# Reading index words in pieces and opening accumulator banks one by one in a fused graph kernel

## The chip, the cores and the metric

One core of one Trainium2 chip runs the whole program in one launch. The metric is the device time of that launch in microseconds. The engines are named as the profile names them: PE is TensorE, DVE is VectorE, ACT is ScalarE, POOL is GpSimd, SP is SyncE, which issues transfers.

## What is computed

Four residual stages work on x of 256 rows of 512: a graph diffusion, a routed feed-forward net, a message-passing stage over edges, and a second routed feed-forward net. The change lies in the third alone. There are 4352 edges and 64 paths; a row of 512 is 16 segments of 32.

```
x1 = x_nodes[src].reshape(-1, 16, 32)
x2 = x_edges.reshape(-1, 16, 32)
i1, i2, i3 = path_indices[:, 0], path_indices[:, 1], path_indices[:, 2]
contrib  = path_coeffs[None, :, None] * x1[:, i1, :] * x2[:, i2, :]
edge_out = zeros.at[:, i3, :].add(contrib)          # 64 paths into 16 segments
out      = zeros.at[dst].add(edge_out)              # edges into 256 nodes
```

The path indices are data, so the kernel holds them in registers: up to six 4-bit segment numbers are packed into one 32-bit word of the small SBUF tile `path_w` (44 words), and an engine loads the words that it needs into its registers and takes the numbers out with register operations.

## The kernel before

The 4352 edges are 34 tiles of 128, in three blocks of 10, 14 and 10 tiles (`BLOCKS`). Within a block the 64 paths follow each other. For one path, a product of a whole block (10 or 14 tiles of 32 columns) is put into one of 12 ring slots (`slot`, `SLOTS`), and then added to the running sums of the segment that the path names. The additions are shared: the first tiles of a block (`KEPT`: 6, 6, 4) are summed by TensorE, which multiplies the product by the identity and accumulates in PSUM (banks 4 to 7 for four tiles, banks 0 and 1 for two more in blocks 0 and 1); the rest are summed by VectorE in SBUF.

The engines follow orders written out by hand and wait for each other's counts:

- VectorE (from line 815): for path p, `multiply(p + 1)`, then `add(p)`. In paths 0 to 15 of blocks 0 and 1 (`DIRECT`) the product is one scalar-tensor-tensor instruction (line 838); in the others ScalarE has scaled the edge columns into the slot (line 506) and VectorE multiplies in place (line 843). An addition (line 852) waits for the count `sums` of the addition before it. At a block's start VectorE waits for the gathered rows and the cleared sums, loads its words (`load_words`, line 213: 25 words for blocks 0 and 1, 22 for block 2, all beginning at word 0) and starts the block's first product.
- TensorE (from line 1118): per block, a load of its 11 words (from word 33), a wait for all copied banks and all sums of the block before, the opening of its banks by a multiplication with zeros (line 1130), then per path one or two matmuls (lines 1135, 1138) and in blocks 0 and 1 a filler after every second path (line 1142). Between the paths of a block the sums of the block before are scattered to the nodes (`scatter`, line 1089, banks 2 and 3). Six matmuls with zeros close the banks (line 1146).
- ScalarE (from line 531): one scaling per path; between them one-hot matrices for the scatter (line 490), the copies of the closed banks to SBUF (`copy_sums`, lines 516 and 521), and for block 2 the clearing of the sums (line 538). It loads 11 words per block (from word 22). The copies of block 1 stand after `LEAD` = 9 scalings of block 2.
- POOL gathers the rows of blocks 1 and 2 by indirect transfers; those of block 2 start when the 64 products of block 0 are made. SP loads later weights as the products advance.

After block 2 its own sums are scattered, the last five tiles in three bf16 parts, and the fourth stage follows.

Of the kernel before, what the change touches and what calls it, by code (L numbers as in the profile page):

```python
# [5 lines left out]
def graph_and_experts(nc, x, src, dst, edge, gnn_w, gnn_b, diff_w, wr, br, wgate, bgate,  # L6
# [5 lines left out]
    N, D = x.shape  # L12
    H = N // P
# [4 lines left out]
    U = 32  # L18
# [27 lines left out]
    assert NS ** 6 <= 2 ** 24  # L46
    LEAD = 9
    NB = len(BLOCKS)
# [5 lines left out]
    DR = 5  # L54
    BEHIND = 14
    DIRECT = [16, 16, 0]
    SPLIT = 5
# [3 lines left out]
    with ExitStack() as ctx:  # L61
# [369 lines left out]
        def _(act):  # L431
# [77 lines left out]

            def copy_sums(b):  # L510
                if b >= 2:
                    act.wait_ge(scattered, FIRST[b - 1])
                for i, q in enumerate(sum_banks(b)):
                    act.wait_ge(block_ps, banks_before(b) + i + 1)
# [16 lines left out]
            for n in range(NP * NB):  # L531
                b, p = n // NP, n % NP
                if b == 1 and p == 0:
                    copy_sums(0)
                if b == 2 and p == 0:
                    act.wait_ge(scattered, FIRST[1])
                    for i in range(BLOCKS[b] - KEPT[b]):
                        nc.scalar.activation(rest_sums[b][:, i, :], zero_b[:, 0:1].broadcast_to([P, D]), ACT.Copy)\
                            .then_inc(cleared[b], 1)
                for m in range(DR, T - SPLIT):  # L540
                    if scattered_at(m - DR) + BEHIND == n:
                        one_hot(m)
                if not direct(b, p):
                    scale(n)
                if b == 2 and p == LEAD - 1:
                    copy_sums(1)
            for m in range(DR, T - SPLIT):
                if scattered_at(m - DR) + BEHIND >= NP * NB:
                    one_hot(m)
            copy_sums(NB - 1)  # L550

# [26 lines left out]
        def _(dve):  # L578
# [235 lines left out]
            dve.wait_ge(gathered_odd, BLOCKS[0] // 2)  # L814
            for b in range(NB):
                tiles, p0 = BLOCKS[b], NP * b
                xg, es = x1g[b % 2], rest_sums[b]
                if b == 0:
                    dve.wait_ge(gathered, copied_before(tiles))
                else:  # L820
                    dve.wait_ge(row_in[b], 16 * tiles)
                if b == 0:
                    dve.wait_ge(xn_out, 16 * H)
                if DIRECT[b]:
                    dve.wait_ge(edge_in[b], 16)
                dve.wait_ge(cleared[b], 1 if b < NB - 1 else BLOCKS[b] - KEPT[b])

                if b:
                    words = load_words(dve, 0, ROW_PATHS + -(-DIRECT[b] // 6))

                def multiply(p):

                    v = slot(p0 + p)[:, 0:tiles, :]
                    if direct(b, p):
                        if p0 + p >= SLOTS:
                            dve.wait_ge(psums, p0 + p + 1 - SLOTS)
                        i2 = single_column(words[ROW_PATHS:], p)
                        nc.vector.scalar_tensor_tensor(
                            out=v, in0=xg[:, 0:tiles, bass.ds(first_column(words, p), U)], scalar=coef_b[:, p:p + 1],
                            in1=edges[:, FIRST[b]:FIRST[b] + tiles, bass.ds(i2, U)], op0=ALU.mult, op1=ALU.mult).then_inc(mults, 1)  # L840
                        return
                    dve.wait_ge(scaled, sum(not direct(*divmod(n, NP)) for n in range(p0 + p + 1)))
                    nc.vector.tensor_tensor(v, xg[:, 0:tiles, bass.ds(first_column(words, p), U)], v, ALU.mult).then_inc(mults, 1)  # L843

                def add(p):

                    if p == 0:
                        dve.wait_ge(mults, p0 + p + 1)
                    if p0 + p:
                        dve.wait_ge(sums, p0 + p)  # L850
                    v = es[:, :, bass.ds(out_column(words, p), U)]
                    nc.vector.tensor_tensor(v, v, slot(p0 + p)[:, KEPT[b]:tiles, :], ALU.add).then_inc(sums, 1)  # L852

                multiply(0)
                for p in range(NP):
                    if p + 1 < NP:
                        multiply(p + 1)
                    add(p)

# [76 lines left out]
        def _(pe):  # L936
# [146 lines left out]
            def scatter(b, n, t):  # L1083
                if t == FIRST[b]:

# [32 lines left out]
            for b in range(NB):  # L1118
# [3 lines left out]
                scatter_at = scatter_paths(b)  # L1122
                if b:
                    pe.wait_ge(block_out, banks_before(b))
                    pe.wait_ge(sums, NP * b)
                else:
                    pe.wait_ge(gathered, copied_before(BLOCKS[0]))
                    pe.wait_ge(gathered_odd, BLOCKS[0] // 2)
                for q in sum_banks(b):
                    mm(bank[q], zero_b[:], dst_ohb[:, 0:2, :].rearrange("p t n -> p (t n)"), start=True, stop=False)  # L1130
                for p in range(NP):
                    to = single_column(words, p)
# [113 lines left out]
```

## Time and profile before

| | before |
|---|---|
| median of 3 runs (lowest to highest) | 311.01 us (309.67 to 311.88) |
| the profiled execution's own time | 310.72 us |
| its span | 308.5 us |
| PE busy | 280.8 us, 91% |
| DVE busy | 224.7 us, 73% |
| ACT busy | 135.9 us, 44% |
| mean granted TensorE clock | 0.978 |

Times within the execution count from the start of the span. "Idle before" of an instruction is the time in which its engine did nothing ahead of it, with what ended that time. Register operations and loads into registers are not counted as busy; they appear as records of an engine's queue (DVEq, PEldq, ACTq). Block 0 runs from 101 to about 145 us, block 1 to about 205, block 2 to about 252.

### The profile page before, as it was taken

Reading aid. Unit: us, or ns where it says so; the run is one execution under the profiler, and the core shown is the slowest. Engines: PE = TensorE matmul, PEld = TensorE weight load, DVE = VectorE, ACT = ScalarE, POOL = GpSimd, SP = SyncE. Lnnn points to the kernel's source line nnn. Section 1 sums busy time; section 2 is a strip of 40 time slices with the busy share of each in tenths; the row PEclk is TensorE's granted clock in tenths of the full one; section 3 lists DMA queues with packets and bytes.
Section 4 is the critical chain, followed back from the end, with each engine's and each line's share of the span. In section 5 each row is a group of like instructions: output and inputs, shape, how many; then the busy total and the mean of one; then the engine's idle time right before and its main releaser. Section 6 shows DMA issues by size and latency. Waiting matters only on the chain.

```text
span 308.5 us, 5733 instructions
## 1 busy us (share of the span) xinstructions
PE 280.8 (91%) x1722; PEld 196.8 (64%) x1728; DVE 224.7 (73%) x640; ACT 135.9 (44%) x272; POOL 38.0 (12%) x49
## 2 busy tenths in 40 slices
PE   5898899999999759999799999976999999999995
PEld 4665598886444559988476767653666664578731
DVE  5969647061358869998899999979799977455231
ACT  3200240002234039980339868496788848012220
POOL 3000040000007720001860000000000022000000
PEclk9999999999999968999999999995999999999999
DMA  6999920000005742431650000003344447000001
GB/s 224 295 405 423 453 91 0 0 3 0 34 34 166 196 117 69 138 80 60 186 146 11 2 0 4 0 19 136 116 160 137 136 129 282 0 2 2 2 0 68
DMA packets 12286, 33.38 MB, mean 108 GB/s; under 512 B 3297, under 2 KB 3298, under 8 KB 12002
## 3 DMA queue, kind: packets, MB, share of 16 engines
q1 hardware_dynamic: 10338, 26.73, 24.4%
q0 software_dynamic: 1920, 6.29, 7.2%
q8 instruction: 15, 0.25, 0.3%
q14 instruction: 13, 0.11, 0.1%
HBM read 31.97 MB, written 1.05 MB: 107 GB/s over the span
## 4 chain that ended last, share of the span: by engine, by line
PE 73%; DVE 9%; ACT 7%; issue 5%; another core or an unknown queue 4%; DVEq 1%; ACTq 1%; POOL 1%; POOLq 0%
PE psum L1135 13%; PE psum L1089 12%; PE psum L1039 9%; PE psum L1138 5%; PE psum L942 5%; PE psum L1063 4%; PE psum L1068 4%; PE psum L974 3%; PE psum L1192 2%; PE psum L1217 2%; PE psum L1211 2%; PE psum L989 2%; DVE big L852 2%; ACT big L516 2%
## 5 line engine op out<-in xcount | busy, mean ns | idle before, releaser
L1089 PE MATMUL psum<-big,dst_oh 128*128 128x512 f32 x116 | 55.6, 608 | 0.0
L506 ACT ACTIVATE prod<-edges,coef_b 128x320 f32 (+1 forms) x65 | 35.1, 586 | 19.2 <-DVE big L852 13.6
L408 POOL DMA_INDIRECT big<-xn_rows,big x24 | 27.3, 1137 | 89.2 <-DMA xn_rows<-xn 48.0
L843 DVE TENSOR_TENSOR prod<-big,prod 128x320 f32<-128x320 f32 (+1 forms) x65 | 34.0, 523 | 0.0
L1135 PE MATMUL psum<-prod,ident 128*128 128x128 f32 x160 | 31.5, 294 | 0.5 <-issue 0.2
L1089 PEld LDWEIGHTS psum<-big,dst_oh 128*128 128x128 f32 x116 | 20.7, 196 | 16.5 <-issue 16.3
L1135 PEld LDWEIGHTS psum<-prod,ident 128*128 128x128 f32 x160 | 24.5, 194 | 8.2 <-issue 7.0
L1039 PE MATMUL psum<-edges,big 128*128 128x256 f32 x128 | 28.3, 380 | 0.0
L852 DVE TENSOR_TENSOR big<-big,prod 128x128 f32 (+2 forms) x80 | 27.8, 347 | 0.2 <-DVE big L852 0.2
L1039 PEld LDWEIGHTS psum<-edges,big 128*128 128x128 f32 x128 | 24.1, 190 | 3.5 <-DVE edges L776 0.3
L506 ACT ACTIVATE xparts<-edges,coef_b 128x320 f32 (+1 forms) x41 | 22.4, 584 | 4.8 <-PE psum L1138 2.5
L843 DVE TENSOR_TENSOR xparts<-big,xparts 128x320 f32<-128x320 f32 (+1 forms) x41 | 21.3, 521 | 1.7 <-ACT prod L506 1.7
L1135 PE MATMUL psum<-xparts,ident 128*128 128x128 f32 x96 | 20.1, 307 | 2.7 <-issue 2.5
L1135 PEld LDWEIGHTS psum<-xparts,ident 128*128 128x128 f32 x96 | 15.1, 202 | 5.9 <-issue 5.3
L1138 PE MATMUL psum<-prod,ident 128*128 128x64 f32 x110 | 18.7, 253 | 0.0
L942 PE MATMUL psum<-iota_b,zero_b 128*128 128x256 bf16 x137 | 18.6, 290 | 0.0
L1142 PE MATMUL psum<-iota_b,zero_b 128*128 128x256 bf16 x64 | 17.8, 279 | 0.0
L852 DVE TENSOR_TENSOR big<-big,xparts 128x192 f32 (+2 forms) x48 | 16.8, 351 | 0.9 <-issue 0.6
L506 ACT ACTIVATE src_t<-edges,coef_b 128x320 f32 (+1 forms) x28 | 15.5, 583 | 4.1 <-PE psum L1135 3.8
L1138 PEld LDWEIGHTS psum<-prod,ident 128*128 128x128 f32 x110 | 17.2, 197 | 0.0
L506 ACT ACTIVATE xn<-edges,coef_b 128x320 f32 (+1 forms) x26 | 14.5, 588 | 4.6 <-PE psum L1138 3.8
L942 PEld LDWEIGHTS psum<-iota_b,zero_b 128*128 128x128 bf16 x137 | 14.0, 104 | 3.2 <-issue 0.7
(193 smaller groups left out, 489.0 us busy)
## 6 DMA issues: line engine op xcount, KB each, us to landing
big<-in_w SPq DMA_DIRECT2D x3, 2048.0 KB, 15.0
edges<-in_f SPq DMA_DIRECT2D x11, 512.0 KB, 3.4
edges<-in_edge SPq DMA_DIRECT2D x1, 3584.0 KB, 23.9
edges<-in_edge SPq DMA_DIRECT2D x1, 2560.0 KB, 24.1
edges<-in_edge SPq DMA_DIRECT2D x5, 512.0 KB, 3.6
edges<-in_f SPq DMA_DIRECT2D x1, 2560.0 KB, 10.2
big<-in_gnn_w SPq DMA_DIRECT2D x1, 1024.0 KB, 6.4
xs<-in_x SPq DMA_DIRECT2D x1, 512.0 KB, 4.2
```

What stands on the lines that cost most here:

```text
L408: nc.gpsimd.indirect_dma_start(out=x1g[b % 2][:, i, :], out_offset=None, in_=xn_rows, in_offset=bass.IndirectOffsetOnAxis(ap=idx_i[:, 0, F ...
L506: nc.scalar.activation(slot(n)[:, 0:BLOCKS[b], :], edges[:, FIRST[b]:FIRST[b] + BLOCKS[b], bass.ds(single_column(words[b], p), U)], ACT.Co ...
L843: nc.vector.tensor_tensor(v, xg[:, 0:tiles, bass.ds(first_column(words, p), U)], v, ALU.mult).then_inc(mults, 1)
L852: nc.vector.tensor_tensor(v, v, slot(p0 + p)[:, KEPT[b]:tiles, :], ALU.add).then_inc(sums, 1)
L942: mm(to[:, 0:N], zero_b[:], iota_b[:], start=True, stop=True)
L1039: last = mm(bank[2 + c % 4][:, n * N:(n + 1) * N], w[:, kc, c * P:(c + 1) * P], xnT[:, kc, :], start=kc == 0, stop=kc == KC - 1)
L1063: last = mm(bank[2 + h], hT[:, c, h * P:(h + 1) * P], w2_sb[:, c, :], start=c == 0, stop=c == HC - 1)
L1068: last = mm(gather_bank(t), src_t[:, h, t * P:(t + 1) * P], xparts[:, k, h, :], start=h == 0 and k == 0, stop=h == H - 1 and k == 2)
L1089: last = mm(bank[2 + h], dst_oh[:, n % DR, h * P:(h + 1) * P], tile_sums(b, t), start=n == 0, stop=False)
L1135: last = mm(path_sums(to), ident[:], product[:, 0:PT].rearrange("p t u -> p (t u)"), start=False, stop=False, skip_group_check=True)
L1138: last = mm(pair_sums(to), ident[:], product[:, PT:KEPT[b]].rearrange("p t u -> p (t u)"), start=False, stop=False, skip_group_check=True)
L1142: mm(bank[4][:, 0:N], zero_b[:], iota_b[:], start=False, stop=False, skip_group_check=True)
```

## The change

VectorE's block loop becomes one loop over all 192 paths. The first product of block b + 1 is therefore issued ahead of the last addition of block b, and its waits move into the product and the addition. The words of the next block are loaded in pieces behind additions (`WORD_PIECES`: word 0, seven words, behind path 52; word 7, seven words, behind path 58; word 22, three words, behind path 61, where the next block has direct products), and words 14 to 21 behind path 4 of the block itself (`LAST_WORDS`).

TensorE waits for one copied bank at a time, opens it, and runs two filler matmuls into bank 4 after each opening; the wait for all sums moves into the first scatter of the block before. ScalarE copies the first four banks of block 1 after 6 scalings of block 2 instead of all six after 9, and the last two after 11.

The core of the diff:

```
-    LEAD = 9
+    LEAD, REST_LEAD = 6, 11
+    WORD_PIECES = [(52, 0, 7), (58, 7, 7), (61, ROW_PATHS, 0)]
+    LAST_WORDS = (4, 14)
...
                 if b == 2 and p == LEAD - 1:
-                    copy_sums(1)
+                    copy_sums(1, 0, PT)
+                if b == 2 and p == REST_LEAD - 1:
+                    copy_sums(1, PT, 8)
...
-                if b:
-                    words = load_words(dve, 0, ROW_PATHS + -(-DIRECT[b] // 6))
...
+            def words_behind(n):
+
+                b, p = divmod(n, NP)
+                if b and p == LAST_WORDS[0]:
+                    words[b][LAST_WORDS[1]:ROW_PATHS] = load_words(dve, LAST_WORDS[1], ROW_PATHS - LAST_WORDS[1])
+                if b + 1 < NB:
+                    for at, lo, count in WORD_PIECES:
+                        if p == at and lo < ROW_PATHS:
+                            words[b + 1][lo:lo + count] = load_words(dve, lo, count)
+                        elif p == at and DIRECT[b + 1]:
+                            words[b + 1][lo:] = load_words(dve, lo, -(-DIRECT[b + 1] // 6))
...
+            multiply(0)
+            for n in range(NP * NB):
+                if n + 1 < NP * NB:
+                    multiply(n + 1)
+                add(n)
+                words_behind(n)
...
             def scatter(b, n, t):
-                if t == FIRST[b]:
+                if n == FIRST[b]:
+                    pe.wait_ge(sums, NP * (b + 1))
+                if t == FIRST[b] or n == 0:
...
-                if b:
-                    pe.wait_ge(block_out, banks_before(b))
-                    pe.wait_ge(sums, NP * b)
-                else:
+                if b == 0:
                     pe.wait_ge(gathered, copied_before(BLOCKS[0]))
                     pe.wait_ge(gathered_odd, BLOCKS[0] // 2)
-                for q in sum_banks(b):
+                for i, q in enumerate(sum_banks(b)):
+                    if b:
+                        pe.wait_ge(block_out, banks_before(b - 1) + i + 1)
                     mm(bank[q], zero_b[:], dst_ohb[:, 0:2, :].rearrange("p t n -> p (t n)"), start=True, stop=False)
+                    for _ in range(2 if b else 0):
+                        mm(bank[4][:, 0:N], zero_b[:], iota_b[:], start=False, stop=False, skip_group_check=True)
```

VectorE's instructions before, at the end of block 0 and the start of block 1 (ISA rows are the register operations that take a segment number out of a word; line 843 is a product, 852 an addition, 838 a direct product):

```order
L852 TENSOR_TENSOR big<-big,prod 128x4x32
L843 ISA [waits scaled]
L843 TENSOR_TENSOR prod<-big,prod 128x320
L852 ISA [waits sums]
L852 TENSOR_TENSOR big<-big,prod 128x4x32
L852 ISA [waits sums]
L852 TENSOR_TENSOR big<-big,prod 128x4x32
L213 TENSOR_LOAD path_w [waits cleared1,edge_in1,row_in1]
L838 ISA [waits psums]
L838 ISA
L838 SCALAR_TENSOR_TENSOR prod<-big,coef_b,edges 128x448
```

The same place in the changed kernel, where lines 854, 864 and 849 are the product, the addition and the direct product, and the load is the third piece:

```order
L215 TENSOR_LOAD path_w
L854 ISA [waits scaled]
L854 TENSOR_TENSOR prod<-big,prod 128x320
L864 ISA [waits sums]
L864 TENSOR_TENSOR big<-big,prod 128x4x32
L849 ISA [waits psums,edge_in1,row_in1]
L849 ISA
L849 SCALAR_TENSOR_TENSOR prod<-big,coef_b,edges 128x448
L864 ISA [waits sums]
L864 TENSOR_TENSOR big<-big,prod 128x4x32
```

The load of all words left the boundary, a piece stands one product earlier, and the direct product of block 1 went ahead of the last addition of block 0.

TensorE before, at the start of block 2 (line 1146 closes banks, 1130 opens them, 1135 is a path):

```order
L1146 MATMUL psum<-big,zero_b 128x512 x6
L213 TENSOR_LOAD path_w
L1130 MATMUL psum<-big,zero_b 128x512 [waits sums,block_out]
L1130 MATMUL psum<-big,zero_b 128x512 x3
L1135 ISA [waits mults]
```

And in the changed kernel (1162 closes, 1144 opens, 1146 is a filler):

```order
L1162 MATMUL psum<-big,zero_b 128x512 x6
L215 TENSOR_LOAD path_w
L1144 MATMUL psum<-big,zero_b 128x512 [waits block_out]
L1146 MATMUL psum<-iota_b,zero_b 128x256 x2
L1144 MATMUL psum<-big,zero_b 128x512 [waits block_out]
L1146 MATMUL psum<-iota_b,zero_b 128x256 x2
L1144 MATMUL psum<-big,zero_b 128x512 [waits block_out]
L1146 MATMUL psum<-iota_b,zero_b 128x256 x2
L1144 MATMUL psum<-big,zero_b 128x512 [waits block_out]
L1146 MATMUL psum<-iota_b,zero_b 128x256 x2
```

The one wait for all copies and sums became four waits for one copy each, with two fillers behind each opening; the word load still stands ahead of them.

## Rows read from the trace of the kernel before

**Rows 1.** The page's first line: span and instructions.

```profile
span 308.5 us, 5733 instructions
```

**Rows 2.** Busy times by stretch: stretch, length, PE, PEld, DVE, ACT, POOL, clock, DMA.

```profile
101.00:145.30 44.30, 39.35 (x290) 35.28 (x287) 40.90 (x127) 24.33 (x48) 7.76 (x8) 0.92 0.39 112
147.70:205.20 57.50, 52.35 (x334) 39.94 (x336) 57.11 (x128) 37.73 (x72) 10.60 (x8) 1.00 0.15 43
206.90:252.50 45.60, 41.88 (x186) 26.46 (x187) 43.38 (x128) 34.54 (x77) 0.00 (x0) 0.93 0.39 128
...
210.60:217.40 6.80, 6.78 (x20) 3.80 (x21) 5.54 (x17) 2.57 (x6) 0.00 (x0) 0.56 0.43 152
```

**Rows 3.** The chain in block 2: start, length, engine and line.

```profile
217.63 1.72 PE psum L1089 x4
219.35 0.89 PE psum L1135 x8
```

**Rows 4.** VectorE's stops, from the timeline: start, length, instruction, [idle before].

```profile
145.31 0.29 DVE L852 TENSOR_TENSOR big<-big,prod 128x128 f32 x1 [0.21 <-DVE big L852]
...
147.71 0.68 DVE L838 SCALAR_TENSOR_TENSOR prod<-big,coef_b,edges 128x448 f32 x1 [2.10 <-issue]
...
204.77 0.42 DVE L852 TENSOR_TENSOR big<-big,xparts 128x256 f32 x1 [0.21 <-DVE big L852]
...
206.93 0.90 DVE L843 TENSOR_TENSOR xparts<-big,xparts 128x320 f32<-128x320 f32 x2 [1.74 <-ACT prod L506]
...
217.95 0.49 DVE L843 TENSOR_TENSOR src_t<-big,src_t 128x320 f32<-128x320 f32 x1 [1.80 <-ACT src_t L506]
```

**Rows 5.** Word loads of line 213, whole span, then from 140 to 150: ns minimum/median/maximum.

```profile
L213 DVEq TENSOR_LOAD <-path_w x3: 1835/1852/2101, 91.7 to 204.9; - x3
L213 PEldq TENSOR_LOAD <-path_w x3: 2637/2645/2831, 97.3 to 204.7; - x3
L213 ACTq TENSOR_LOAD <-path_w x3: 2377/2398/2575, 98.5 to 200.1; - x3
...
L213 PEldq TENSOR_LOAD <-path_w x1: 2645/2645/2645, 145.4 to 145.4; - x1
L213 DVEq TENSOR_LOAD <-path_w x1: 1852/1852/1852, 145.5 to 145.5; - x1
```

**Rows 6.** VectorE's timeline in blocks 0, 1 (twice) and 2.

```profile
143.01 0.28 DVE L852 TENSOR_TENSOR big<-big,src_t 128x128 f32 x1
143.22 0.48 DVE L843 TENSOR_TENSOR prod<-big,prod 128x320 f32<-128x320 f32 x1
...
143.82 0.48 DVE L843 TENSOR_TENSOR prod<-big,prod 128x320 f32<-128x320 f32 x1
...
152.68 0.41 DVE L852 TENSOR_TENSOR big<-big,xparts 128x256 f32 x1
...
153.95 0.67 DVE L838 SCALAR_TENSOR_TENSOR src_t<-big,coef_b,edges 128x448 f32 x1
...
201.53 0.42 DVE L852 TENSOR_TENSOR big<-big,prod 128x256 f32 x1
...
202.73 0.62 DVE L843 TENSOR_TENSOR xn<-big,xn 128x448 f32<-128x448 f32 x1
...
208.41 0.35 DVE L852 TENSOR_TENSOR big<-big,xparts 128x192 f32 x1
...
209.35 0.49 DVE L843 TENSOR_TENSOR prod<-big,prod 128x320 f32<-128x320 f32 x1
```

**Rows 7.** ScalarE's timeline at the start of block 2: scalings and copies.

```profile
205.79 1.90 ACT L506 ACTIVATE prod<-edges,coef_b 128x320 f32 x4
...
207.60 2.01 ACT L516 ACTIVATE big<-psum 128x512 f32<-128x512 f32 x4
...
209.50 1.07 ACT L521 ACTIVATE big<-psum 128x512 f32<-128x512 f32 x2
```

**Rows 8.** TensorE's timeline: the opening of block 2's banks.

```profile
210.62 1.89 PE L1130 MATMUL psum<-big,zero_b 128*128 128x512 bf16 x4 [4.04 <-ACT big L521]
```

More of the change, by code:

```diff
@@ L508, in scale, with copy_sums @@
                                      ACT.Copy, scale=coef_b[:, p:p + 1]).then_inc(scaled, 1)
-            def copy_sums(b):
+            def copy_sums(b, lo, hi):
                 if b >= 2:
                     act.wait_ge(scattered, FIRST[b - 1])
-                for i, q in enumerate(sum_banks(b)):
+                for i, q in enumerate(sum_banks(b)[lo:hi], lo):
                     act.wait_ge(block_ps, banks_before(b) + i + 1)
@@ L533, in _ @@
                 if b == 1 and p == 0:
-                    copy_sums(0)
+                    copy_sums(0, 0, 8)
                 if b == 2 and p == 0:
@@ L549, in _ @@
                     one_hot(m)
-            copy_sums(NB - 1)
+            copy_sums(NB - 1, 0, 8)
             act.wait_ge(sums, NP * NB)
@@ L814, in _ @@
             dve.wait_ge(gathered_odd, BLOCKS[0] // 2)
[L815 to L819, printed above, removed]
-                else:
[L821 to L826, printed above, removed]
-                if b:
-                    words = load_words(dve, 0, ROW_PATHS + -(-DIRECT[b] // 6))
[L831 to L858, printed above, removed]
@@ new lines, in _ @@
+            words = [words] + [[None] * ROW_PATHS for _ in range(1, NB)]
+            def words_behind(n):
[8 more added lines that the diff above has]
+                            words[b + 1][lo:] = load_words(dve, lo, -(-DIRECT[b + 1] // 6))
@@ new lines, in multiply @@
+            def multiply(n):
+                b, p = divmod(n, NP)
+                tiles, xg = BLOCKS[b], x1g[b % 2]
+                if p == 0:
+                    if b == 0:
+                        dve.wait_ge(gathered, copied_before(tiles))
+                        dve.wait_ge(xn_out, 16 * H)
+                    else:
+                        dve.wait_ge(row_in[b], 16 * tiles)
+                    if DIRECT[b]:
+                        dve.wait_ge(edge_in[b], 16)
+                v = slot(n)[:, 0:tiles, :]
+                if direct(b, p):
+                    if n >= SLOTS:
+                        dve.wait_ge(psums, n + 1 - SLOTS)
+                    i2 = single_column(words[b][ROW_PATHS:], p)
+                    nc.vector.scalar_tensor_tensor(
+                        out=v, in0=xg[:, 0:tiles, bass.ds(first_column(words[b], p), U)], scalar=coef_b[:, p:p + 1],
+                        in1=edges[:, FIRST[b]:FIRST[b] + tiles, bass.ds(i2, U)], op0=ALU.mult, op1=ALU.mult).then_inc(mults, 1)
+                    return
+                dve.wait_ge(scaled, sum(not direct(*divmod(m, NP)) for m in range(n + 1)))
+                nc.vector.tensor_tensor(v, xg[:, 0:tiles, bass.ds(first_column(words[b], p), U)], v, ALU.mult).then_inc(mults, 1)
@@ new lines, in add @@
+            def add(n):
+                b, p = divmod(n, NP)
+                if p == 0:
+                    dve.wait_ge(mults, n + 1)
+                    dve.wait_ge(cleared[b], 1 if b < NB - 1 else BLOCKS[b] - KEPT[b])
+                if n:
+                    dve.wait_ge(sums, n)
+                v = rest_sums[b][:, :, bass.ds(out_column(words[b], p), U)]
+                nc.vector.tensor_tensor(v, v, slot(n)[:, KEPT[b]:BLOCKS[b], :], ALU.add).then_inc(sums, 1)
+            multiply(0)
@@ L1122, in _ @@
                 scatter_at = scatter_paths(b)
-                if b:
-                    pe.wait_ge(block_out, banks_before(b))
-                    pe.wait_ge(sums, NP * b)
-                else:
+                if b == 0:
                     pe.wait_ge(gathered, copied_before(BLOCKS[0]))
                     pe.wait_ge(gathered_odd, BLOCKS[0] // 2)
-                for q in sum_banks(b):
+                for i, q in enumerate(sum_banks(b)):
+                    if b:
+                        pe.wait_ge(block_out, banks_before(b - 1) + i + 1)
                     mm(bank[q], zero_b[:], dst_ohb[:, 0:2, :].rearrange("p t n -> p (t n)"), start=True, stop=False)
+                    for _ in range(2 if b else 0):
+                        mm(bank[4][:, 0:N], zero_b[:], iota_b[:], start=False, stop=False, skip_group_check=True)
                 for p in range(NP):
```

## The prediction

> **What bounds the kernel now.** I read the page first for the span, then the busy times by stretch, then the chain that ended last, and then every stop of VectorE in the path stage, since the diff is in that stage alone. The profiled execution took 310.72 us, its span is 308.5 [rows 1]; 2.2 us lie around the span and are left alone. The median of the runs shown is 311.01, so 0.29 above the execution that I work from.
>
> The path stage has three blocks of 64 paths. VectorE is busy 40.9 of 44.3 us in the first, 57.1 of 57.5 in the second and 43.4 of 45.6 in the third [rows 2]; it has no other work there than one product and one addition per path. In blocks 0 and 1 TensorE has room to spare, so VectorE sets the end. In block 2 the chain runs through TensorE [rows 3]: fourteen scatters of 1.72 us and 64 paths of about 0.22 (0.89 for four), 38.2 us, but VectorE, which needs 0.67 per path, is as full from 217.95 on. So what VectorE loses or gains from the end of block 0 on counts, one for one, unless TensorE is later still.
>
> VectorE stops five times from there on [rows 4]: 0.21 and 2.10 us between blocks 0 and 1, 0.21 and 1.74 between blocks 1 and 2, and 1.80 in block 2. The 0.21 are the last addition of a block, which waits for the addition before it and has no product in front of it to hide this. The 2.10 and 1.74 are the reading of the words: the load record lies inside each pause, 1852 ns for 25 words and 1835 ns for 22 [rows 5]. The 1.80 is a product whose ring slot was not free, because TensorE had begun block 2 late: it waited 4.04 us for the six copies [rows 8].
>
> **The change part by part.**
>
> *The boundaries.* The first product of the next block goes ahead of the last addition, and no load stands there any more. All four pauses at the two boundaries go: 2.31 + 1.95 = 4.26 us. The next product's inputs are there: its slot was freed eleven paths earlier, its rows and edges had landed (the pauses are put down to issue and to ScalarE, to no transfer [rows 4]), and ScalarE, with nine scalings of block 2 at 0.47 us behind it at 207.60 [rows 7], must have begun them by 203.4, ahead of 204.5, when VectorE would now want the first.
>
> *TensorE's start of block 2.* ScalarE now makes six scalings ahead of the copies instead of nine. Four in a row took 1.90 us [rows 7], so three fewer bring the copies forward by about 1.36, from 207.60 to 206.24. The first four, which are all that block 2 needs, then end at 208.25 instead of 210.57 for all six. TensorE does not open a bank when the first copy ends: its own word load stands ahead of the openings, starts at 204.7 and takes 2637 ns [rows 5], to 207.4. From then on a bank takes about 0.48 us (four openings of 512 columns took 1.89 at the lower clock [rows 8], so 0.24 each at the upper one, and two fillers of 256 columns as much again), and the first path comes near 209.3 rather than 212.5. That is 3 us of cover; VectorE's 1.80 us stop goes away, since its thirteenth product wants a slot only 12 x 0.67 = 8 us after its first. TensorE also loses the slow stretch after its pause (granted clock 0.56 from 210.6 to 217.4 [rows 2], so mostly the lower of its two levels, 1.2 GHz). Both are worth 1.80 us in all, as VectorE then is alone in setting the end. At the first boundary the opening by banks brings nothing: TensorE's load began at 145.4 and took 2645 [rows 5], to 148.1, and six banks at 0.48 make 151.0; VectorE, slower in block 1, does not wait for it. The two copies that now come after five more scalings hold ScalarE 1.07 us [rows 7], less than the lead it has. The fillers, 20 matmuls, lie in these waits.
>
> Each of the five stops is counted 0.08 short, since instructions that follow without a pause overlap by that much (an addition of 0.28 is followed after 0.21 [rows 6]). **Saved: 4.26 + 1.80 + 5 x 0.08 = 6.5 us.**
>
> *The pieces.* Now seven loads stand between an addition and the next product: words 0-6, 7-13 and 22-24 in block 0 (paths 52, 58, 61), 14-21 in block 1 (path 4), 0-6 and 7-13 at its end, 14-21 in block 2 (path 4). A load keeps VectorE's issue, not its arithmetic: nothing behind it is issued until it is done. How much of it is hidden follows from four rows at each place. An addition can be issued 0.21 after the one before it has ended [rows 4]; a product follows 0.33 after that plus the load (206.93 - 204.77 - 1.84), one of the scalar-tensor form 0.55 (147.71 - 145.31 - 1.85). In block 0: 143.01 + 0.28 + 0.21 + 0.33 = 143.83, and the product now starts at 143.82: nothing is left to hide a load. The same sum gives 0.10 us of cover among the scalar-tensor products of block 1 (153.85 against 153.95), 0.24 at its end (202.49 against 202.73) and 0.05 in block 2 (209.30 against 209.35) [rows 6]. So a piece costs nearly its full length.
>
> No row shows a load of 3, 7 or 8 words. From below: in proportion to VectorE's own loads, 1.835 / 22 = 0.08 us a word, so 0.56, 0.24 and 0.64 us. From above: the length does not depend on the number, 1.84 us each. Between the ends stand the loads of eleven words on ScalarE (2377) and TensorE (2637) [rows 5]: 0.216 and 0.240 a word. Proportion does not fit: 25 words cost VectorE 17 ns more than 22, and half as many cost the others more. What fits all of them, as an estimate, is one access of 0.22 to 0.26 us per word, with four words at once where a load begins on a 16-byte boundary: 22 = 5 x 4 + 2 and 25 = 6 x 4 + 1 are both 7 accesses (0.26 each), while the others begin at words 22 and 33 and get none. I take this: words 0-6 are 4 accesses, 1.05 us; 7-13 are 7, 1.84; 22-24 are 3, 0.79; 14-21 are 8, 2.10. With plain 0.216 to 0.240 a word the sum below is 9.5 to 10.7, so it does not hang on the groups of four.
>
> Block 0: 1.05 + 1.84 + 0.79 = 3.7. Block 1: (2.10 - 0.10) + (1.05 - 0.24) + (1.84 - 0.24) = 4.4. Block 2: 2.10 - 0.05 = 2.05. **Added: 10.1 us.** The bounds: 0.08 a word gives 1.36 + 1.18 + 0.59 = 3.1; 1.84 each gives 5.52 + 4.94 + 1.79 = 12.3.
>
> The Trainium skill ("Runtime: NRT & Kernel Launch", section "Instruction fetch mechanics") puts a register load at about 200 ns a register, told there of loads from HBM. By it the pieces would be 1.4, 0.6 and 1.6 us, the added time 8.6 and the result 312.8. ScalarE's 216 ns a word agree with it, VectorE's 1852 ns for 25 words do not; the measured rows decide here. As a mechanism it is the likeliest case below at a slightly lower price, and it speaks against this change as that does.
>
> **Net: 310.72 + 10.1 - 6.5 = 314.3 us**; 9.5 to 10.7 gives 313.7 to 314.9.
>
> **The rivals.**
>
> 1. *A load costs the same whatever its size.* For: 1835 and 1852 for 22 and 25 words. Against: eleven words elsewhere took longer, not the same, and the engines should not differ so. 310.72 + 12.3 - 6.5 = 316.5.
> 2. *Four words at once wherever a load begins.* For: 7 accesses again for both VectorE loads. Against: eleven words would then be 5 accesses of 0.48 and 0.53 on ScalarE and TensorE, twice VectorE's. Pieces of 1.05, 0.79 and 0.53: 2.89 + 2.05 + 0.48 = 5.4; 309.6, no change.
> 3. *The other side: the price goes with the words, 0.08 each, and the pieces hide.* The place is the issue between addition and product, the price 3.1 us. For: a load splits into equal shares, and 25 words at 2101 ns [rows 5] beside 22 at 1835 lie on one line. Against: the other load of 25. 310.72 + 3.1 - 6.5 = 307.3, faster. The point that decides is 0.93 us per load on average (6.5 / 7): below it the change gains, above it loses.
> 4. *The change does not do what it says*, for TensorE: its own word load stands in front of the openings. That is in the sum already; were the whole 1.80 kept, 316.1.
>
> **How the numbers follow.** The likeliest, 0.50: 0.22 to 0.26 a word, 313.7 to 314.9, I say 314.3. Rival 1 with what is left of rival 4: 0.18. Rival 2: 0.15. Rival 3: 0.17. A measurement of this kernel can tell about 1% from no change, so 307.9 and 314.1 are the limits against the median. Half of the likeliest case and nearly all of rival 1 lie above: slower 0.44; the other half with rival 2 between: same 0.41; most of rival 3 below: faster 0.15. The range leaves out half of rival 3 below and little above: 308.0 to 316.8. The likeliest alone: 313.5 to 315.2.
>
> **What would show each step.** The loads are records of VectorE's queue on the line of the register load: seven besides the first, and their lengths (1.05, 1.84, 0.79, 2.10, or 1.84 each, or 0.56) decide between the cases at once. VectorE should then show idle time of nearly that length behind the additions of paths 52, 58, 61 and 4, and none at the two boundaries or near the thirteenth product of block 2. TensorE's pause before block 2 should be under 1.5 us with the clock staying at 2.4 GHz, and its first path some 4.7 us behind VectorE's first product. I am wrong if the loads are shorter than 0.9 us on average, if products run on while a load is under way, or if TensorE rather than VectorE ends block 2.

## The result and the profile after

The changed kernel takes 313.42 us (median of 10 runs, 312.51 to 314.57), beside 310.32 for the kernel before on the same chip: a ratio of 1.0106, 95% interval 1.0082 to 1.0130. It is slower by 3.1 us, 1.0%: the interval leaves out a ratio of 1, but 313.42 lies just under the 314.1 from which the prediction would have called it slower. The forecast was 314.3. No difference in this document reaches 2%, so each is read by its interval. The ratios leave out single disturbed executions, which the medians include (718.55 us with VectorE's part alone, 367.41 with the shifted pieces, 408.0 and 565.02 of the kernel before). Its profiled execution took 313.6 us, and from it these rows come. First the page: the span, to set beside [rows 1], and the granted clock in 40 slices of 7.8 us.

```profile
span 311.8 us, 5779 instructions
...
PEclk9999999999999969999599999998999999999999
```

The busy times by stretch, with the columns of [rows 2]; each stretch ends where VectorE has done the last addition of its block.

```profile
101.00:150.10 49.10, 41.25 (x290) 36.41 (x289) 41.43 (x128) 25.04 (x48) 7.49 (x9) 0.91 0.35 102
150.10:209.60 59.50, 55.55 (x347) 41.47 (x348) 55.80 (x126) 38.58 (x73) 11.52 (x10) 0.96 0.16 46
209.60:256.30 46.70, 45.43 (x212) 29.40 (x214) 44.70 (x132) 36.28 (x82) 0.00 (x0) 0.96 0.38 128
```

VectorE, third of the busy columns, now idles 7.7 us in block 0 and 3.7 in block 1; before it was 3.4 and 0.4, with the two pauses of [rows 4] between the stretches.

VectorE's word loads, from line 215 (count, ns minimum/median/maximum, first and last start), for four windows: the end of block 0, path 4 of block 1 with the first load at its end, the two loads at its end, and path 4 of block 2.

```profile
L215 DVEq TENSOR_LOAD <-path_w x3: 741/1045/1637, 140.0 to 148.1; - x3
...
L215 DVEq TENSOR_LOAD <-path_w x2: 1042/1441/1840, 154.7 to 199.2; - x2
...
L215 DVEq TENSOR_LOAD <-path_w x2: 1042/1334/1625, 199.2 to 205.1; - x2
...
L215 DVEq TENSOR_LOAD <-path_w x1: 1840/1840/1840, 214.4 to 214.4; - x1
```

In the order of the program the seven take 1045, 1637 and 741 ns, then 1840, 1042 and 1625, then 1840. Behind each stands a stop, in VectorE's timeline:

```profile
141.31 0.49 DVE L854 TENSOR_TENSOR xn<-big,xn 128x320 f32<-128x320 f32 x1 [0.93 <-ACT prod L508]
...
146.54 0.49 DVE L854 TENSOR_TENSOR prod<-big,prod 128x320 f32<-128x320 f32 x1 [1.52 <-issue]
...
149.06 0.49 DVE L854 TENSOR_TENSOR prod<-big,prod 128x320 f32<-128x320 f32 x1 [0.62 <-issue]
...
156.93 0.68 DVE L849 SCALAR_TENSOR_TENSOR src_t<-big,coef_b,edges 128x448 f32 x1 [1.60 <-issue]
...
200.46 0.62 DVE L854 TENSOR_TENSOR src_t<-big,src_t 128x448 f32<-128x448 f32 x1 [0.67 <-ACT xn L508]
...
207.03 0.62 DVE L854 TENSOR_TENSOR prod<-big,prod 128x448 f32<-128x448 f32 x1 [1.26 <-issue]
...
216.43 0.49 DVE L854 TENSOR_TENSOR prod<-big,prod 128x320 f32<-128x320 f32 x1 [1.68 <-ACT xn L508]
```

The stops add up to 8.28 us, and with 0.08 each for the overlap that they cost, to 8.84. Three are put down to ScalarE, but each of these products begins 0.2 to 0.3 us after its load has ended (140.0 + 1.05 against 141.31). The five stops of [rows 4] are gone. The first products of blocks 1 and 2 follow the addition before them without a pause:

```profile
149.77 0.71 DVE L849 SCALAR_TENSOR_TENSOR prod<-big,coef_b,edges 128x448 f32 x1
...
210.52 0.48 DVE L854 TENSOR_TENSOR xparts<-big,xparts 128x320 f32<-128x320 f32 x1
```

Behind the load of path 4 no stop of VectorE is left in block 2 until its last addition at 255.88. TensorE, along which most of the chain runs there, waits at the end for VectorE's products, so VectorE ends the block:

```profile
254.40 0.46 PE L1151 MATMUL psum<-xparts,ident 128*128 128x128 f32 x2 [0.28 <-DVE xparts L854]
```

### The profile page after: what moved, and what is told of

Same layout as the page of the kernel before. It is cut to its first block, busy times and chain, and to the rows that moved or that the text cites. A ratio compares the mean times of both kernels' runs of the same rounds, so it can differ in the third digit from the quotient of the medians.

```text
span 311.8 us, 5779 instructions
## 1 busy us (share of the span) xinstructions
PE 285.5 (92%) x1742; PEld 200.5 (64%) x1748; DVE 225.1 (72%) x640; ACT 136.0 (44%) x272; POOL 36.8 (12%) x49
## 3 DMA queue, kind: packets, MB, share of 16 engines
HBM read 31.97 MB, written 1.05 MB: 106 GB/s over the span
## 4 chain that ended last, share of the span: by engine, by line
PE 76%; DVE 9%; issue 6%; ACT 3%; another core or an unknown queue 2%; DVEq 2%; POOL 1%; ACTq 0%; POOLq 0%
PE psum L1151 14%; PE psum L1104 12%; PE psum L1052 9%; PE psum L1154 6%; PE psum L955 5%; PE psum L1076 4%; PE psum L1081 4%; PE psum L987 2%; DVE big L864 2%; PE psum L1208 2%; PE psum L1233 2%; PE psum L1227 2%; PE psum L1002 2%; PE psum L1158 2%
## 5 line engine op out<-in xcount | busy, mean ns | idle before, releaser
L1104 PE MATMUL psum<-big,dst_oh 128*128 128x512 f32 x116 | 53.9, 593 | 0.0
L410 POOL DMA_INDIRECT big<-xn_rows,big x24 | 26.1, 1086 | 94.2 <-DMA xn_rows<-xn 48.0
L1151 PE MATMUL psum<-prod,ident 128*128 128x128 f32 x160 | 32.4, 300 | 3.6 <-DVE prod L854 2.7
L1151 PEld LDWEIGHTS psum<-prod,ident 128*128 128x128 f32 x160 | 24.9, 198 | 11.7 <-issue 10.7
L1154 PEld LDWEIGHTS psum<-prod,ident 128*128 128x128 f32 x110 | 17.7, 202 | 0.0
```

The costliest lines, as they stand in the source:

```text
L410: nc.gpsimd.indirect_dma_start(out=x1g[b % 2][:, i, :], out_offset=None, in_=xn_rows, in_offset=bass.IndirectOffsetOnAxis(ap=idx_i[:, 0, F ...
L1104: last = mm(bank[2 + h], dst_oh[:, n % DR, h * P:(h + 1) * P], tile_sums(b, t), start=n == 0, stop=False)
L1151: last = mm(path_sums(to), ident[:], product[:, 0:PT].rearrange("p t u -> p (t u)"), start=False, stop=False, skip_group_check=True)
L1154: last = mm(pair_sums(to), ident[:], product[:, PT:KEPT[b]].rearrange("p t u -> p (t u)"), start=False, stop=False, skip_group_check=True)
```

## The experiments

**One part of the change at a time.** First VectorE's part alone. TensorE's and ScalarE's lines are those of before:

```diff
-    LEAD, REST_LEAD = 6, 11
+    LEAD = 9
...
-                for i, q in enumerate(sum_banks(b)):
-                    if b:
-                        pe.wait_ge(block_out, banks_before(b - 1) + i + 1)
...
+                if b:
+                    pe.wait_ge(block_out, banks_before(b))
+                    pe.wait_ge(sums, NP * b)
```

> VectorE's part of the change alone: word loads in pieces, first product ahead of the last addition. TensorE and ScalarE stand as before the change: one wait for all six copies, no fillers, nine scalings ahead of the copies. If the loads set the loss (theory): the same eight loads and about 8.8 us of stops as in the changed kernel, and in block 2 the product that reuses the first slot of the ring waits again for TensorE, for about 1.80 + 2.10 - 1.84 = 2 us, since VectorE comes to the block's start 2.1 us sooner and loses 1.84 at path 4: 313.4 + 2 = 315.4 us. If TensorE's earlier openings, its fillers or the split copies cost time (rival A): below 313.4, about 312.

Measured: 312.88 us, ratio 1.0112 (1.0093 to 1.0131). The whole loss of the changed kernel is in VectorE's part. The forecast of 315.4 was 2.5 too high, since its wait of 2 us at a ring slot did not come. By its number alone the time lies on rival A's side, but the next experiment shows that TensorE's and ScalarE's part costs nothing. Two rows of that kernel, TensorE's opening of block 2 and VectorE's stop behind the load of path 4:

```profile
214.72 1.04 PE L1141 MATMUL psum<-big,zero_b 128*128 128x512 bf16 x4 [1.18 <-ACT big L523]
...
215.83 0.49 DVE L852 TENSOR_TENSOR prod<-big,prod 128x320 f32<-128x320 f32 x1 [1.68 <-ACT xn L508]
```

TensorE waited 1.18 us here and not 4.04 [rows 8]: VectorE's loads had kept it at block 1 for longer (its closing products begin at 210.78, 0.9 us behind VectorE's first product of block 2, and 1.6 ahead of it in the kernel before). While VectorE stood still at path 4, TensorE caught up. So with these loads in place TensorE's earlier start has nothing left to save.

Then TensorE's and ScalarE's part alone, on the kernel before:

```diff
-    LEAD = 9
+    LEAD, REST_LEAD = 6, 11
...
+                for i, q in enumerate(sum_banks(b)):
+                    if b:
+                        pe.wait_ge(block_out, banks_before(b - 1) + i + 1)
...
+                    for _ in range(2 if b else 0):
+                        mm(bank[4][:, 0:N], zero_b[:], iota_b[:], start=False, stop=False, skip_group_check=True)
```

> TensorE's and ScalarE's part of the change alone: each bank opened behind its own copy, fillers between the openings, six and eleven scalings ahead of the copies. VectorE as before, with its two loads at the boundaries. Theory: only VectorE's stop of 1.80 us in block 2 goes, 310.3 - 1.9 = 308.4 us. Rival A (openings, fillers or split copies cost time of their own): 310.3 or more.

Measured: 307.94 us, ratio 0.9961 (0.9947 to 0.9974), so a gain of 0.8 to 1.6 us. Its TensorE timeline at the start of block 2:

```profile
206.86 0.38 PE L1133 MATMUL psum<-big,zero_b 128*128 128x512 bf16 x1 [0.84 <-ACT big L516]
...
208.60 0.61 PE L1140 MATMUL psum<-xparts,ident 128*128 128x128 f32 x4
```

Here the part does what the prediction said: the pause is 0.84 us, the first path comes at 208.60 (about 209.3 was forecast), the clock stays at its upper level (1.00 from 206 to 224 us), and of VectorE's stop of 1.80 us only 0.15 is left.

**Fewer loads.** The changed kernel with one load a block:

```diff
-                if b and p == LAST_WORDS[0]:
-                    words[b][LAST_WORDS[1]:ROW_PATHS] = load_words(dve, LAST_WORDS[1], ROW_PATHS - LAST_WORDS[1])
...
+                if b + 1 < NB and p == 61:
+                    words[b + 1] = load_words(dve, 0, ROW_PATHS + -(-DIRECT[b + 1] // 6))
```

> The changed kernel with one load a block in place of the pieces: 25 words behind path 61 of block 0, 22 words behind path 61 of block 1. Theory (a load's length is set by 16-byte groups from its first word, and VectorE stands still for the length less about 0 to 0.24 us): 1.85 + 1.60 + 2 x 0.08 = 3.6 us of stops in place of 8.8, so 313.4 - 5.2 = 308.2 us. Rival B (each word costs its 0.22 us wherever it stands): 47 words, 10.3 us, 315 us. Rival C (the loss comes with the reordered code itself, not with the loads): 313 us or little less.

Measured: 307.65 us, ratio 0.9950 (0.9935 to 0.9964). Two stops are left of the seven:

```profile
146.22 0.49 DVE L848 TENSOR_TENSOR prod<-big,prod 128x320 f32<-128x320 f32 x1 [1.73 <-issue]
...
204.44 0.63 DVE L848 TENSOR_TENSOR xparts<-big,xparts 128x448 f32<-128x448 f32 x1 [1.46 <-ACT src_t L508]
```

With 0.08 each that is 3.35 us in place of 8.84. (A third stop, 0.32 us at 209.87 in block 2, has no load in front of it.) The loss is in the pieces, not in the reordering, and a load of 25 words stops VectorE little longer than one of seven from word 7 (1.73 against 1.52 us).

**What a load costs.** Fifteen loads of different size and place were put ahead of VectorE's first one, in the kernel before.

> The kernel before, with fifteen further word loads of VectorE, each on a line of its own, ahead of its first one; what they load is not used, and the time is not looked at. Theory, from the loads measured so far (0.345 us for four words from word 0, 0.59 for five from word 20, 1.04 for seven from word 0, 1.63 for seven from word 7, 1.84 for eight from word 14, 1.85 for 25 from word 0): about 0.09 us, and 0.26 for each four words of a load that begins at a multiple of four, 0.23 for each word left over, and 0.23 for every word of a load that begins elsewhere. So 1 word 0.3 us, 2 words 0.5, 3 words 0.75, 4 words from word 0 0.35 but from word 1 or 2 0.97, 8 words from word 0 or 16 0.60 but from word 14 1.84, 16 words from word 16 1.1 but from word 1 3.7, 25 words from word 0 1.85. Rival (the number of words alone decides whether four go at once): 4 words 0.35 and 16 words 1.1 wherever they begin. Rival (0.22 us a word): 16 words 3.6 and 25 words 5.6 everywhere.

Nothing used their words, and the trace shows only VectorE's three own loads: the fifteen were not in the program. What remains is a second execution of the kernel before, 309.53 us, used below. The loads were put in again with their words used:

```diff
+            dve.load(spare[:4], path_w[0:1, 0:4])
+            look(spare[:4])
+            dve.load(spare[:4], path_w[0:1, 1:5])
+            look(spare[:4])
```

> The kernel before, with fifteen further word loads of VectorE ahead of its first one, each on a line of its own; the first and the last word of each now set the column that a small addition reads, so that the loads stay in the program (those of the run before were not in it). The additions go to a tile of zeros and change nothing; the time is not looked at. Expected lengths as before: with 0.09 us, 0.26 for each four words of a load that begins at a multiple of four, 0.23 for each word left over and for every word of a load that begins elsewhere: 1 word 0.3 us, 2 words 0.55, 3 words 0.75, 4 words from word 0 0.35 but from word 1 or 2 0.97, 8 words from word 0 or 16 0.60 but from word 14 1.84, 16 words from word 16 1.1 but from word 1 3.7, 25 words from word 0 1.85. Rival (the number of words alone decides whether four go at once): 4 words 0.35 and 16 words 1.1 wherever they begin. Rival (0.22 us a word): 16 words 3.6 and 25 words 5.6 everywhere.

Twelve of the rows, one per line of the source. The words loaded are, in this order: 1; 0-1; 0-2; 0-3; 1-4; 0-6; 7-13; 0-7; 14-21; 1-16; 16-31; 0-24.

```profile
L825 DVEq TENSOR_LOAD <-path_w x1: 314/314/314, 98.2 to 98.2; - x1
...
L827 DVEq TENSOR_LOAD <-path_w x1: 533/533/533, 98.9 to 98.9; - x1
...
L829 DVEq TENSOR_LOAD <-path_w x1: 752/752/752, 100.1 to 100.1; - x1
...
L831 DVEq TENSOR_LOAD <-path_w x1: 356/356/356, 101.6 to 101.6; - x1
...
L833 DVEq TENSOR_LOAD <-path_w x1: 975/975/975, 102.6 to 102.6; - x1
...
L837 DVEq TENSOR_LOAD <-path_w x1: 1075/1075/1075, 106.0 to 106.0; - x1
...
L839 DVEq TENSOR_LOAD <-path_w x1: 1621/1621/1621, 107.8 to 107.8; - x1
...
L841 DVEq TENSOR_LOAD <-path_w x1: 610/610/610, 110.1 to 110.1; - x1
...
L843 DVEq TENSOR_LOAD <-path_w x1: 1851/1851/1851, 111.4 to 111.4; - x1
...
L847 DVEq TENSOR_LOAD <-path_w x1: 3601/3601/3601, 115.3 to 115.3; - x1
...
L849 DVEq TENSOR_LOAD <-path_w x1: 1101/1101/1101, 119.6 to 119.6; - x1
...
L851 DVEq TENSOR_LOAD <-path_w x1: 1866/1866/1866, 121.4 to 121.4; - x1
```

Four words take 356 ns from word 0 and 975 from word 1, sixteen 1101 from word 16 and 3601 from word 1, eight 610 from word 0 and 1851 from word 14. The first word decides: from a multiple of four, each whole four words take about 0.25 us and each word left over 0.22 to 0.26; from elsewhere every word takes 0.22 ((3601 - 975) / 12); about 0.09 us come on top. Both rivals are out.

Two statements of the Trainium skill bear on these rows. The 200 ns a register of "Runtime: NRT & Kernel Launch", section "Instruction fetch mechanics", agree with the loads that begin off a multiple of four (3601 / 16 = 225 ns) and not with the others (1101 / 16 = 69). "DMA: Bandwidth & Descriptors", section "Latency and other measured facts", has a floor of about 600 ns for a register load; one word took 314 ns here (567 as VectorE's first load), so the measurement decides.

**The price put to use.** The changed kernel with twelve pieces of four or five words, each beginning at a multiple of four:

```diff
-    WORD_PIECES = [(52, 0, 7), (58, 7, 7), (61, ROW_PATHS, 0)]
-    LAST_WORDS = (4, 14)
+    WORD_PIECES = [(48, 0), (52, 4), (56, 8), (60, 12), (61, 20)]
+    LAST_WORDS = (4, 16)
```

> The changed kernel with more and smaller pieces, each beginning at a multiple of four words: words 0-3, 4-7, 8-11, 12-15 and 20-24 behind paths 48, 52, 56, 60 and 61, and 16-19 behind path 4 of the next block; twelve loads in place of seven. Theory (four words at once from a 16-byte boundary, 0.07 + 0.22 us for each such access): 0.29 us for four words, 0.51 for five; stops of 4 x 0.29 + 0.51 in block 0, 0.19 at path 4, 5 x 0.05 at the end of block 1 and 0.24 in block 2, 2.3 to 3 us in all, so 313.4 - 8.8 + 2.7 = 307.3 us. Rival B (0.22 us a word): 10 us, 314.6 us or more. Rival D (a floor of about 0.7 us a load, as the load of three words took): twelve loads, 8.4 less 1.7 of cover, 311 us.

Measured: 306.70 us, ratio 0.9914 (0.9897 to 0.9931), the lowest of all and below both kernels. Its loads at the end of block 0, and those from the end of block 1 to path 4 of block 2:

```profile
L215 DVEq TENSOR_LOAD <-path_w x5: 341/349/593, 136.9 to 146.1; - x5
...
L215 DVEq TENSOR_LOAD <-path_w x6: 343/346/348, 192.1 to 209.0; - x6
```

Twelve loads leave stops only in block 0 (five, 1.29 us in all) and one of 0.18 in block 2; in block 1 a load of 0.345 us is covered, and no stop is left there.

The control moves each piece by one word, so that none of the pieces of four begins at a multiple of four. It has two more loads, of one word each:

```diff
-    WORD_PIECES = [(48, 0), (52, 4), (56, 8), (60, 12), (61, 20)]
-    LAST_WORDS = (4, 16)
+    WORD_PIECES = [(48, 0, 1), (49, 1, 4), (53, 5, 4), (57, 9, 4), (61, 13, 4), (61, 21, 4)]
+    LAST_WORDS = (4, 17)
```

> The kernel with twelve pieces of VectorE's words, each piece of four shifted by one word, so that it begins at 1, 5, 9, 13, 17 or 21 and not at a multiple of four; word 0 is loaded by itself behind path 48. Nearly the same words in nearly the same places. Theory (the first word decides): 0.97 us for a piece in place of 0.345; stops of 5.13 in block 0, 0.87 at path 4 of block 1, 3.24 at its end and 0.92 in block 2, 10.2 and 0.08 for each of the eleven stops, 11.0 us; 313.4 - 8.8 + 11.0 = 315.6 us. Rival (the number of words decides, four at once wherever they begin): about 307.5 us, as with the pieces that begin at multiples of four.

```profile
L215 DVEq TENSOR_LOAD <-path_w x6: 318/964/971, 137.2 to 149.4; - x6
```

Measured: 314.45 us, ratio 1.0137 (1.0101 to 1.0172). Moving the first word by one costs some 7 us (0.0223 of 310), of which the two loads of one word make about 0.6 (an estimate: a stop of 0.20 in block 0, and one of 0.94 instead of 0.59 at the end of block 1, with 0.08 for the first). The forecast was 1.2 too high: a load of 0.97 us left a stop of 0.84 in block 0 and of 0.57 to 0.59 at the end of block 1, so the products hid more of each than I had allowed.

Then the loads of the other two engines were begun at a multiple of four as well:

```diff
-                words = load_words(pe, ROW_PATHS + COL_PATHS, COL_PATHS)
+                words = load_words(pe, ROW_PATHS + COL_PATHS - 1, COL_PATHS + 1)[1:]
...
-                    words[b] = load_words(act, ROW_PATHS, COL_PATHS)
+                    words[b] = load_words(act, ROW_PATHS - 2, COL_PATHS + 2)[2:]
```

> The kernel with the twelve aligned pieces, and with TensorE's and ScalarE's word loads begun at a multiple of four as well: TensorE reads twelve words from word 32 in place of eleven from word 33, ScalarE thirteen from word 20 in place of eleven from word 22, and both ignore the words too many. If the price of a load goes by its first word on every engine: TensorE's three loads fall from 2.64 to about 0.9 us, ScalarE's from 2.38 to about 1.1. Since VectorE alone sets the end of the path stage there, the time stays: 306.7 us, within 0.5. Rival (TensorE's first path of block 2 counts): it begins 0.75 us sooner and the time falls to 306.0 or below.

```profile
L215 PEldq TENSOR_LOAD <-path_w x3: 852/864/1037, 97.7 to 206.3; - x3
L215 ACTq TENSOR_LOAD <-path_w x3: 1012/1031/1220, 99.0 to 201.6; - x3
```

The price holds on all three engines: 864 ns for twelve words where eleven took 2645, and 1031 for thirteen where eleven took 2398 [rows 5]. The time, 307.44 us, ratio 0.9934 (0.9911 to 0.9958), is 0.7 above the forecast, where 0.5 was allowed; the interval overlaps that of the twelve pieces alone. So the shorter loads of TensorE and ScalarE bring nothing that can be told, and the rival, 306.0 or below, did not come.

**The fillers.** The changed kernel without them:

```diff
-                    for _ in range(2 if b else 0):
-                        mm(bank[4][:, 0:N], zero_b[:], iota_b[:], start=False, stop=False, skip_group_check=True)
```

> The changed kernel without the two filler products behind each bank's opening. Theory (VectorE sets the end): TensorE's first path of block 2 comes up to 0.9 us sooner, VectorE waits for it in neither case, 313.4 us within 0.6. Rival (the fillers hold the clock up at the block's start): the granted clock of the first scatters of block 2 falls as it did in the kernel before, VectorE's stop of 1.8 us at a ring slot is back, 315 us.

Measured: 313.24 us, ratio 1.0119 (1.0096 to 1.0143), the same as with them. But they do move TensorE. Its timeline at the start of block 1, first of the changed kernel (the closing products of block 0, the first opening, the first path), then without fillers (the openings, the first path):

```profile
151.41 2.34 PE L1162 MATMUL psum<-big,zero_b 128*128 128x512 bf16 x5 [0.22 <-issue]
153.54 0.63 PE L1144 MATMUL psum<-big,zero_b 128*128 128x512 bf16 x1
...
157.02 0.39 PE L1151 MATMUL psum<-prod,ident 128*128 128x128 f32 x2
```

```profile
152.17 2.29 PE L1144 MATMUL psum<-big,zero_b 128*128 128x512 bf16 x6 [0.15 <-ACT big L518]
154.30 0.42 PE L1149 MATMUL psum<-prod,ident 128*128 128x128 f32 x2
```

With the fillers the first path comes 2.7 us later, of which 0.6 is a shift of the whole block (the product behind the second load starts at 146.54 and 145.93). Some of the rest is the clock: without fillers it is back at 1.00 from 151 to 153 us, with them it is 0.50. VectorE did not wait for TensorE in this execution of either kernel. The rival is out: without fillers no stop at a ring slot came, and the first four scatters of block 2 took 1.88 us, as with them.

**The changed kernel once more.**

> The changed kernel once more, for a second profile. VectorE stopped 4.3 us in all between 105 and 119 us in its first profile, 2.9 in the kernel before and 3.2 to 3.3 in the three other kernels with the changed code of VectorE. If 1 us of the 4.3 is chance of that one execution: 3.2 to 3.3 here, and an execution of about 312.6 us. If it belongs to this kernel: 4.3 again and 313.6 us.

It took 313.86 us. VectorE's busy time from 102 to 118 us, where VectorE, TensorE and ScalarE all stop several times, mostly put down to issue: the kernel before, the changed kernel, the changed kernel again (columns of [rows 2]).

```profile
102.00:118.00 16.00, 11.52 (x69) 10.16 (x67) 12.89 (x36) 4.50 (x10) 6.82 (x7) 0.79 0.45 129
```

```profile
102.00:118.00 16.00, 11.57 (x68) 10.12 (x67) 11.98 (x35) 4.38 (x10) 6.52 (x7) 0.79 0.46 132
```

```profile
102.00:118.00 16.00, 11.70 (x66) 10.12 (x65) 12.47 (x36) 4.34 (x9) 6.91 (x7) 0.79 0.48 134
```

VectorE is 0.91 us less busy there in the first profile and 0.42 in the second, so half of it did not recur; neither of the two expectations was met. The execution was not shorter for it, because of a stop that the first one did not have:

```profile
164.90 0.68 DVE L849 SCALAR_TENSOR_TENSOR xn<-big,coef_b,edges 128x448 f32 x1 [0.78 <-PE psum L1154]
```

VectorE waits for a ring slot in block 1, because TensorE began that block late.

## Why the prediction came close, and where it missed

*The direction and the main cause held.* Each of the seven loads keeps VectorE's issue for most of its length, and that outweighs what the boundaries give back. VectorE's part alone reproduces the loss, and fewer loads, or loads from a multiple of four, turn it into a gain. The time, 313.42, lies inside the range but just under the 313.5 to 315.2 of the likeliest case alone.

*The loads: mechanism right, size off.* "Added: 10.1 us" measured 8.84. The lengths were 1.05, 1.64, 0.74 and 1.84 us where 1.05, 1.84, 0.79 and 2.10 stood; a word by itself is 0.22 to 0.23 us, and I had taken the 0.26 that VectorE's own rows give for four at once. This makes 1.0 us over the seven, and the cover, 0.93 us instead of 0.63, makes the other 0.3. The fours from a multiple of four words, an estimate from three rows, held in the table, in the twelve pieces and in their control. Rivals 1 to 3 fall: 741 and 1840 ns are not one price; rival 2 had 1.05 us for seven words from word 7 and 0.53 for eight from word 14, and they took 1.64 and 1.84; and none of the seven loads is near 0.08 us a word. One sum of the prediction is off: with the 200 ns a register of the Trainium skill ("Runtime: NRT & Kernel Launch", section "Instruction fetch mechanics") the cover that it allows gives 8.8 us added and 313.0, not 8.6 and 312.8. That is near the measured 8.84 in the sum alone, as it makes both loads of seven words 1.4 us where 1.05 and 1.64 were measured.

*The boundaries: right.* The 4.26 us of [rows 4] and four overlaps of 0.08 are gone.

*The stop in block 2: right in kind, too large.* I counted 1.80 us from one execution. The second execution of the kernel before has 0.49 there:

```profile
216.78 0.49 DVE L859 TENSOR_TENSOR src_t<-big,src_t 128x320 f32<-128x320 f32 x1 [0.49 <-ACT src_t L506]
```

TensorE's pause is 4.04 us in both, but the granted clock from 210.6 to 217.4 is 0.75 there and 0.56 in [rows 2]. The part alone gains 0.8 to 1.6 us. And in the changed kernel even this is not saved by TensorE's part: without it the stop is gone too, as VectorE's own load at path 4 gives TensorE the time. So rival 4 has the time wrong (the 1.80 us went), but it is right that TensorE's part does nothing in this kernel.

*TensorE's clock: half wrong.* "TensorE also loses the slow stretch" holds behind the opening of block 2: the first four scatters take 1.88 us there, and 3.58 in the kernel before. But "the clock staying at 2.4 GHz" failed: a slow stretch now lies ahead of each boundary. I saw TensorE's pause before the block shrink, and not that VectorE's new stops would leave TensorE without products there (1.45 us idle at 147.24, 1.21 at 207.86). In the changed kernel its mean granted clock is 0.50, its lower level of 1.2 GHz, from 149 to 153 us, and 0.58 from 210 to 214; in the kernel before it was 1.00 and 0.50 there. That these pauses are the cause is argued and not shown: the kernel before has a pause of 2.06 us ahead of 149.33, and its clock does not fall there. The rows of the changed kernel (TensorE's pause, the two stretches, the scatters), and behind them the first stretch in the kernel with the twelve aligned pieces, whose stops ahead of it are short:

```profile
147.24 0.48 PE L1151 MATMUL psum<-prod,ident 128*128 128x128 f32 x2 [1.45 <-DVE prod L854]
...
149.00:153.00 4.00, 3.56 (x13) 2.30 (x14) 3.92 (x9) 1.35 (x3) 2.56 (x3) 0.50 0.30 75
...
210.00:214.00 4.00, 3.78 (x15) 2.42 (x16) 4.00 (x12) 2.67 (x7) 0.00 (x0) 0.58 0.14 33
...
215.98 1.88 PE L1104 MATMUL psum<-big,dst_oh 128*128 128x512 f32 x4
```

```profile
149.00:153.00 4.00, 3.15 (x20) 1.79 (x19) 4.00 (x10) 2.84 (x6) 3.39 (x3) 1.00 0.65 186
```

So TensorE's first path of block 2 came 5.0 us behind VectorE's first product (215.54 - 210.52; 4.7 was forecast), and the copies waited for TensorE's late closing products rather than for ScalarE. In the first profile this cost VectorE nothing; in the second it cost 0.78 us in block 1, where I had said that VectorE does not wait.

*Not in my sum:* the longer stops between 102 and 118 us, 0.9 us in the first profile and 0.4 in the second, and two small stops, 0.24 us at 118.84 and 0.20 at 138.48. From the start of its first product to that of its nineteenth addition, behind the first of these stops, VectorE takes 18.13 us in the place of 17.16. All kernels stop between 102 and 118, but those with VectorE's changed code mostly more: its busy time there is 12.89 to 13.07 us in the three executions with the old code and 11.65 to 12.93 in the eight with the changed one, and the stop of 0.24 is in all eight and in none of the three. What stops the engines there stays open; none of the runs was made to find its cause.

For the first profile of each kernel, with 0.97 us up to the nineteenth addition and 0.28 for the second small stop: 8.84 - 4.58 - 1.88 + 0.97 + 0.28 = 3.6 us. From the start of its first product to that of its last addition VectorE takes 154.76 us (101.12 to 255.88) in the place of 151.17 (100.93 to 252.10), 3.6 more; the stage began 0.2 us later, what follows it is 0.5 shorter, and the span rose by 311.8 - 308.5 = 3.3. For the second profiles it is 154.91 in the place of 149.50, 5.4 more, mostly because the stop saved was only 0.49 and the one of 0.78 in block 1 came on top. That the forecast came within a microsecond is in part luck, since its errors cancel: the loads cost 1.3 less than I said, the stop saved was up to 1.3 smaller, and the early stops took some.

## What to carry to other kernels

Splitting a blocking register load into pieces pays only if the sum of the pieces does not grow: measure the price by size and by first word before placing them, and let each piece begin at a multiple of four words and last no longer than the slack between two instructions. A load taken off a boundary is not hidden by that; it stops the engine wherever it stands, unless there is issue slack at that place, which the distance between instructions shows. A stop read from one execution, above all one that hangs on the clock, should be read in a second one before it enters a sum.

## What was not expected

A load's first word alone changes its price by up to 3.3 times on VectorE (1101 and 3601 ns for sixteen words), and by nearly as much on TensorE (864 ns for twelve words against 2645 for eleven); one word's shift of the pieces moves the whole kernel by some 7 us. Behind the same pause of 4.04 us TensorE's clock stayed down for differently long in two executions of what is the same program: the first four scatters took 2.26 us in the one and 3.58 in the other, and VectorE's stop behind them was 0.49 and 1.80. And the fillers, put in to keep TensorE busy while it waits, came too late to keep its clock up in block 1: it was down from 149 us on, and the first bank is opened at 153.54.
